# State-space layer with FFN: r*r sums moved among the squares of e, weight loads moved forward, new order at the head

**Profiler page.** One profiled execution on the slowest core, in us unless ns is written; L12 is line 12 of the kernel. 1 busy time (PEld: TensorE's weight loads), 2 busy tenths in 40 slices (PEclk: granted clock), 3 DMA queues, 4 the chain that ended last, 5 costly groups with the idle time before them and its releaser, 6 DMA issues.

```text
span 1271.2 us, 28226 instructions; the slowest of 8 cores (1259.5 to 1271.2 us)
## 1 busy us (share of the span) xinstructions
PE 924.7 (73%) x8754; PEld 584.4 (46%) x8913; DVE 1167.4 (92%) x615; ACT 988.4 (78%) x1711; POOL 959.5 (75%) x656
## 2 busy tenths in 40 slices
PE   4466666675698996765587997676689998878851
PEld 1344444444455654444454554444455555445431
DVE  1999999999999999999998899999999999999725
ACT  1577776777777899899777699999877798988444
POOL 1976767677996767889996577798997667799932
PEclk9588898989899998888899899888789999999976
DMA  7497778665569865443659875345649975567955
GB/s 111 92 150 130 135 115 148 110 115 102 121 114 192 177 140 75 59 119 80 158 102 154 167 161 91 64 82 125 136 91 169 166 146 107 100 142 154 167 101 158
DMA packets 336433, 159.67 MB, mean 126 GB/s; under 512 B 311216, under 2 KB 319632, under 8 KB 334496
## 3 DMA queue, kind: packets, MB, share of 16 engines
q1 hardware_dynamic: 325680, 133.32, 54.5%
q0 software_dynamic: 10608, 24.55, 11.7%
HBM read 83.29 MB, written 25.23 MB: 85 GB/s over the span
## 4 chain that ended last, share of the span: by engine, by line
DVE 27%; ACT 25%; issue 22%; POOL 7%; PE 6%; SPq 6%; DMA 5%; ACTq 1%; DVEq 0%; POOLq 0%
DVE h L1530 25%; ACT dae_x L1162 12%; ACT dae_x L1160 7%; POOL g L617 3%; SPq L485 3%; SPq L440 2%; POOL r_b L721 2%; DMA x_b<-xT 2%; PE pa L860 1%; PE pb L929 1%; DMA w_sl<-wbf 1%; DMA out<-r_b 1%; ACT delta L1143 1%; ACT delta L1149 1%; PE pa L1022 1%
## 5 line engine op out<-in xcount | busy, mean ns | idle before, releaser
L1530 DVE TENSOR_TENSOR_SCAN h<-dae_x,pa 128x1024 bf16<-128x1024 f32 x512 | 1120.4, 2263 | 28.4 <-PE pa L860 17.3
L617 POOL TENSOR_TENSOR g<-h,C_rep 128x1024 bf16<-128x1024 bf16 x320 | 678.0, 2126 | 215.0 <-DVE h L1530 207.9
L860 PE MATMUL pa<-diagB,uT 128*128 128x128 bf16 x4096 | 365.1, 232 | 239.4 <-DVE h L1530 228.0
L1160 ACT ACTIVATE dae_x<-delta,c_A 128x512 f32<-128x512 bf16 x512 | 367.1, 717 | 186.2 <-DVE h L1530 184.9
L860 PEld LDWEIGHTS pa<-diagB,uT 128*128 128x128 bf16 x4096 | 271.8, 103 | 416.4 <-issue 397.4
L1162 ACT ACTIVATE dae_x<-delta,c_A 128x511 f32<-128x511 bf16 x512 | 361.7, 707 | 0.0
L929 PE MATMUL pb<-r_b,w_sl 128*128 128x512 bf16 x746 | 194.0, 381 | 12.1 <-DMA w_sl<-wbf 10.9
L822 PE MATMUL pb<-g,eye_b 128*128 128x512 bf16 x318 | 131.2, 413 | 12.6 <-DVE h L1530 3.5
L839 PE MATMUL pb<-diagC,hT 128*128 128x128 bf16 x1536 | 129.4, 232 | 2.8 <-DMA hT<-h 2.6
L839 PEld LDWEIGHTS pb<-diagC,hT 128*128 128x128 bf16 x1536 | 107.8, 105 | 22.6 <-issue 10.2
L929 PEld LDWEIGHTS pb<-r_b,w_sl 128*128 128x128 bf16 x768 | 71.8, 98 | 85.8 <-issue 15.6
(11 more groups left out here) (175 smaller groups left out, 734.5 us busy)
## 6 DMA issues: line engine op xcount, KB each, us to landing
w_sl<-wbf SPq DMA_DIRECT2D x64, 512.0 KB, 4.3
x_b<-xT POOLq DMA_DIRECT2D x16, 512.0 KB, 8.6
wbf<-wsw POOLq DMA_DIRECT2D x16, 512.0 KB, 6.2
out<-r_b SPq DMA_DIRECT2D x8, 1024.0 KB, 4.3
C_rep<-bcscr SPq DMA_DIRECT2D x20, 256.0 KB, 4.4
out<-r_b POOLq DMA_DIRECT2D x4, 1024.0 KB, 6.4
hT<-h SPq DMA_TRANSPOSE x192, 3.6
out<-diagB SPq DMA_DIRECT2D x4, 512.0 KB, 5.9
```

Source lines behind the costliest of these rows:

```text
L617: e.tensor_tensor(s.g[:, g % NG, :, :], s.h[:, p, :, :], s.C_rep[:, GP.index(p), :, :], ALU.mult).then_inc(S["cmul"], 1)
L860: mm = e.matmul(s.ps_b[:, k % 2, n, tb * 128:(tb + 1) * 128], s.uT[:, j % 3, tb, :], s.diagB[:, p, tb, n, :], start=True, stop=True, skip_ ...
L1160: e.activation(s.dae_x[:, k % 3, 0, :], s.delta[:, j % 3, :], AF.Exp, scale=s.c_A[:, n:n + 1])
L1530: e.tensor_tensor_scan(s.h[:, p, :, :].rearrange("p n t -> p (n t)"), s.dae_x[:, k % 3, :, :].rearrange("p n t -> p (n t)"), s.ps_b[:, k % ...
```

**Old kernel.**

| what | value |
|---|---|
| median of 3 runs (lowest to highest) | 1273.83 us (1272.97 to 1273.92) |
| profiled execution, its own time | 1272.74 us |
| its span, slowest core | 1271.2 us |
| spans of the 8 cores | 1259.5 to 1271.2 us |
| granted TensorE clock, cores | 0.892 to 0.911 |
| VectorE busy | 1167.4 us (92%) |
| ScalarE busy | 988.4 us (78%) |
| GpSimd busy | 959.5 us (75%) |
| TensorE matmul busy | 924.7 us (73%) |

**Reference program.**

```python
def reference(x, x_proj_w, dt_proj_w, dt_proj_b, A_log, D_param, weight, scale):
    # x: (8, 2048, 2048)
    x_dbl = einsum('bld,kd->blk', x, x_proj_w)          # 128 + 16 + 16
    delta = softplus(x_dbl[..., :128] @ dt_proj_w.T + dt_proj_b)
    B, C = x_dbl[..., 128:144], x_dbl[..., 144:]
    # state[t] = exp(delta * -exp(A_log)) * state[t-1] + delta * B * x
    # y[t] = sum over the 16 states of state[t] * C[t]
    x = layernorm(x + y + x * D_param)
    e = (x @ weight) * scale                            # 2048 x 2048, ternary
    v = max(norm(e), 1e-7)
    e = e * tanh(v) / (v + 1e-7)
    e = e * min(0.99 / max(norm(e), 1e-7), 1)
    return layernorm(x + e)
```

**Modification.** In the tail, the four sums of r*r of the last chunk stand behind the squares of e tiles 5, 7, 9 and 11, not ahead of those of tiles 0, 2, 4 and 6; the variance of r is computed after e tile 14, not 9; and the column sums trail the FFN tiles by 3, not 2. Six of the 16 remaining weight tiles (before: two) are loaded by the sync queue within the steps of the last chunk, into free slots of r_b and e_k; the other ten go to w_sl and diagB. At the head, u of the first two tiles is computed by GpSimd (before: VectorE), x_proj_w is loaded in quarters between the quarters of x, the last quarter of x in two parts, two of three C diagonals are made after steps 1 and 3, and the second transpose of u is issued after the C_rep loads.

```diff
@@ -64,7 +64,7 @@
 S_V2 = 82
 RT_LAST = (120, 121, 121, 123, 123, 125, 125)
-S_WR = 100
+S_WR = (100, 103, 106, 109, 112, 115)
 S_R2 = (89, 98, 107, 116)
 FFN_STEP = 5
@@ -95,7 +95,9 @@
              "ffs", "mean2", "two", "mm", "q1", "q", "arg", "nmr")
 AROWS_LAST = ("lv", "v", "w", "lnq", "rq")
-ST_LAG = 2
+ST_LAG = 3
+SRR_LAST = (5, 7, 9, 11)
 AROWS = ("lnve", "rs2", "lv", "v", "w", "ld", "rd", "lo", "ro")
@@ -162,20 +164,29 @@
     return P_FFN - (-sum(PART[:kt + 1]) // P_STEP)
-def rest_at(kt):
-    return sum(NDT - PART[q] for q in range(4, kt))
+def rest_places():
+    sizes = [("r", 40), ("e", 8), ("w0", 16), ("w1", 16), ("d", 128)]
+    places, i, at = [], 0, 0
+    for kt in range(NKT):
+        n = NDT - PART[kt]
+        while at + n > sizes[i][1]:
+            i, at = i + 1, 0
+        places.append((sizes[i][0], at))
+        at += n
+    return places
+REST = rest_places()
+N_EARLY = sum(where in ("r", "e") for where, at in REST)
 def mean_last(dt):
     return max(107 + dt, NP * dt + 17)
-def tile_u(j):
-    return ("u_h", j + 1) if j < 2 else ("u", j - 1)
 def gth(k):
@@ -299,28 +310,19 @@
         return {0: 16, 1: 18, 2: 20, 3: 22, 4: 0, 5: 2, 6: 4, 7: 6, 8: 8,
                 11: 10, 14: 12}[kt]
+    def w_rest_in(s, kt):
+        where, at = REST[kt]
+        flat = {"r": s.r_b[:, 12:22, :].rearrange("p s t -> p (s t)"),
+                "e": s.e_k[:].rearrange("p s t -> p (s t)"),
+                "w0": s.w_sl[:, 0, :, :].rearrange("p d k -> p (d k)"),
+                "w1": s.w_sl[:, 1, :, :].rearrange("p d k -> p (d k)"),
+                "d": s.diagB[:].rearrange("p k b n t -> p (k b n t)")}[where]
+        return flat[:, at * 128:(at + NDT - PART[kt]) * 128].rearrange(
+            "p (d k) -> p d k", k=128)
     def w_rest(s, kt, dt):
-        if kt >= 4:
-            q = (rest_at(kt) + dt - PART[kt]) * 128
-            return s.diagB[:].rearrange("p k b n t -> p (k b n t)"
-                                        )[:, q:q + 128]
-        if kt >= 2:
-            return s.w_sl[:, kt % 2, dt, :]
-        q = 12 + 4 * kt + dt // 4
-        return s.r_b[:, q, dt % 4 * 128:dt % 4 * 128 + 128]
-    def w_rest_in(s, kt):
-        n = PART[kt]
-        if kt >= 4:
-            q = rest_at(kt) * 128
-            return s.diagB[:].rearrange("p k b n t -> p (k b n t)")[
-                :, q:q + (NDT - n) * 128].rearrange("p (d k) -> p d k", k=128)
-        if kt >= 2:
-            return s.w_sl[:, kt % 2, n:NDT, :]
-        q = 12 + 4 * kt
-        return s.r_b[:, q:q + 4, :].rearrange("p s (d k) -> p (s d) k", k=128
-                                              )[:, n:NDT, :]
+        return s.w_rest_in(kt)[:, dt - PART[kt], :]
     def e_last(s, kt):
@@ -347,9 +349,9 @@
             e.dma_start(out=out[:], in_=in_).then_inc(S["const_in"], 16)
         s.sync_bc(e, 0)
         s.sync_ut(e, 0)
-        s.sync_ut(e, 1)
         for p in GP:
             s.sync_crep(e, 0, p)
+        s.sync_ut(e, 1)
         for k in range(NK):
             c, st = divmod(k, STEPS)
             j, p = divmod(k, NP)
@@ -362,9 +364,9 @@
                 if c == LAST and st == (part_done(kt - 2) if kt >= 2 else
                                         kt_done(kt + NKT - 2)):
                     s.load_w(e, NCH * NKT + kt)
-            if c == LAST and st == S_WR:
-                s.load_w_rest(e, 0)
-                s.load_w_rest(e, 1)
+            for kt in range(N_EARLY):
+                if c == LAST and st == S_WR[kt]:
+                    s.load_w_rest(e, kt)
             if k < NK and p - 1 in TP:
                 s.sync_ht(e, j, TP.index(p - 1))
             if p == 3 and 2 <= j + 1 < NJ:
@@ -470,7 +472,7 @@
     def sync_ut(s, e, j):
         S = s.sem
-        e.wait_ge(S[tile_u(j)[0]], tile_u(j)[1])
+        e.wait_ge(S["u"], j + 1)
         if j >= 3:
             e.wait_ge(S["b_mm"], (j - 2) * NP)
         e.dma_start_transpose(out=s.uT[:, j % 3, :, :],
@@ -503,35 +505,46 @@
     def load_w_rest(s, e, kt):
         S = s.sem
-        if kt < 2:
+        where = REST[kt][0]
+        if where == "r":
             e.wait_ge(S["ffn_mm"], NCH * NKT)
             e.wait_ge(S["rt_in"], LAST * NDT * 16)
-        elif kt < 4:
-            e.wait_ge(S["part_mm"], NKT - 3 + kt)
+        elif where == "e":
+            e.wait_ge(S["et0"], LAST * NKT // 2 * 16)
+            e.wait_ge(S["et1"], LAST * NKT // 2 * 16)
+        elif where == "d":
+            e.wait_ge(S["b_mm"], NK)
         else:
-            e.wait_ge(S["b_mm"], NK)
+            e.wait_ge(S["part_mm"], NKT - 1 if where == "w0" else NKT)
         e.dma_start(out=s.w_rest_in(kt), in_=s.wbf_d[kt, :, PART[kt]:NDT, :]
-                    ).then_inc(S["wr%d" % kt if kt < 2 else "wl%d" % kt], 16)
+                    ).then_inc(S["wr%d" % kt], 16)
     def gpsimd_program(s, e):
         S = s.sem
-        e.dma_start(out=s.c_xpw[:], in_=s.xpw_d).then_inc(S["xpw_in"], 16)
         for q in range(4):
+            e.dma_start(out=s.c_xpw[:, q * 4:q * 4 + 4, :],
+                        in_=s.xpw_d[:, q * 4:q * 4 + 4, :]
+                        ).then_inc(S["xpw%d" % q], 16)
             s.gpsimd_x(e, 0, q)
         e.dma_start(out=s.c_dtw[:], in_=s.dtw_d).then_inc(S["dtw_in"], 16)
-        for p in range(NH, NP):
+        s.tile_u(e, 0)
+        for p in range(NH, 5):
             s.diag_b(e, 0, p, S["diag"])
-        for w in range(NTP):
-            s.diag_c(e, 0, w)
+        s.tile_u(e, 1)
+        for p in range(5, NP):
+            s.diag_b(e, 0, p, S["diag"])
+        s.diag_c(e, 0, 0)
         for k in range(NK):
             c, st = divmod(k, STEPS)
             j, p = divmod(k, NP)
             if k > 0 and (k - 1) % NP in GP:
                 s.gpsimd_cmul(e, k - 1)
+            if k in (2, 4):
+                s.diag_c(e, 0, k // 2)
             if p == 4 and j + 2 < NJ:
-                s.tile_u(e, j + 2, S["u"])
+                s.tile_u(e, j + 2)
             if p == 6 and NDT <= j + 2 < NJ:
                 s.gpsimd_carry(e, j + 2)
             for g in range(NKT):
@@ -556,7 +569,7 @@
             if hit and hit[0] == LAST - 1:
                 s.gpsimd_norm(e, hit[1])
         s.gpsimd_cmul(e, NK - 1)
-        for kt in range(2, NKT):
+        for kt in range(N_EARLY, NKT):
             s.load_w_rest(e, kt)
         for kt in range(NKT):
             s.gpsimd_prod(e, kt)
@@ -575,14 +588,17 @@
         S = s.sem
         if c * 4 + q >= 6:
             e.wait_ge(S["d_mm"], (c * 4 + q - 6) * 4 + 4)
-        j = c * NDT + q * 4
+        j = (c * NDT + q * 4) % 24
         xin = s.xT_d.rearrange("(dt p) l -> p dt l", p=128)[
             :, q * 4:q * 4 + 4, c * TL:(c + 1) * TL]
-        e.dma_start(out=s.x_b[:, j % 24:j % 24 + 4, :], in_=xin
+        n = 2 if c == 0 and q == 3 else 4
+        e.dma_start(out=s.x_b[:, j:j + n, :], in_=xin[:, 0:n, :]
                     ).then_inc(S["xq%d" % q], 16)
-    def tile_u(s, e, j, done):
+        if n < 4:
+            e.dma_start(out=s.x_b[:, j + n:j + 4, :], in_=xin[:, n:4, :]
+                        ).then_inc(S["xh"], 16)
+    def tile_u(s, e, j):
         S = s.sem
         c, dt = divmod(j, NDT)
         e.wait_ge(S["sp_ln"], j + 1)
@@ -591,7 +607,7 @@
         if j >= 2:
             e.wait_ge(S["ut%d" % ((j - 2) % 3)], ((j - 2) // 3 + 1) * 16)
         e.tensor_tensor(s.u_b[:, j % 2, :], s.delta[:, j % 3, :],
-                        s.x_slot(j), ALU.mult).then_inc(done, 1)
+                        s.x_slot(j), ALU.mult).then_inc(S["u"], 1)
     def gpsimd_carry(s, e, j):
@@ -744,10 +760,12 @@
     def tensor_program(s, e):
         S = s.sem
-        e.wait_ge(S["xpw_in"], 16)
         for dt in range(NDT):
             if dt % 4 == 0:
+                e.wait_ge(S["xpw%d" % (dt // 4)], 16)
                 e.wait_ge(S["xq%d" % (dt // 4)], 16)
+            if dt == 14:
+                e.wait_ge(S["xh"], 16)
             s.bc_mm(e, 0, dt)
             s.du_mm(e, 0, dt, s.ps_f(0))
         e.wait_ge(S["dtw_in"], 16)
@@ -986,7 +1004,7 @@
         for kt in range(2, NKT):
             s.ffn_rest(e, kt, PART[kt], NDT)
             s.ffn_mean(e, kt)
-            if kt == 2:
+            if kt == ST_LAG:
                 e.wait_ge(S["mrow_ev"], NCH)
                 e.matmul(s.ps_st, s.eye_b[:], s.zero_b[:], start=True,
                          stop=False, skip_group_check=True)
@@ -1017,7 +1035,7 @@
                 e.wait_ge(S["part_ev"], NKT - 1 + kt)
             elif kt >= 6:
                 e.wait_ge(S["e_ev_v"], kt - 5)
-            e.wait_ge(S["wr%d" % kt if kt < 2 else "wl%d" % kt], 16)
+            e.wait_ge(S["wr%d" % kt], 16)
         for dt in range(first, end):
             e.matmul(s.ps_late(kt), s.w_rest(kt, dt),
                      s.r_b[:, (LAST * NDT + dt) % NR, :],
@@ -1095,13 +1113,13 @@
         s.scalar_mean(e, LAST)
         s.scalar_mrow(e, LAST)
         for kt in range(NKT):
-            if kt < 2 * NTB and kt % 2 == 0:
-                s.scalar_srr(e, LAST, kt // 2)
```

(16 more changed lines are left out.)

**Outcome.** Faster: a run takes 1.5% less time than it did.

The changed kernel takes 1253.80 us (median of 4 runs, 1252.41 to 1256.37) against 1273.83 us before: ratio 0.985, interval [0.9835, 0.9865], 20 us less. The forecast was 1258.0 us, between 1253.0 and 1265.5.

The account below looks back on a forecast made before the run. VectorE's scans set the pace between head and tail, so gains come at the ends: tail 12 us net plus head 4.5, less 0.5 for waits, is 16 us, giving 1258.0 us, between 1253.0 and 1265.5.

Parts of the forecast that it names:

- The stall: Tail: TensorE stands 14.18 us for squares of e queued on ScalarE behind the first r*r sum; reordering removes this.
- The clock after the stall: Tail, TensorE: seven matmuls after the stall took 3.15 us, a later seven 1.67; without the gap 1.5 us goes too.
- What is given back in the tail: Tail: about 3.7 us lost from 15.7 gross, as four sums of 1.91 us fit between squares and variance moves near the end.
- The early weight loads: Tail: first three weight loads of tiles 3 to 8 land during the scans, so TensorE can go on at once.
- The charge of 0.5 us: Between the scans: four more weight loads among the scans' transposes cost 0.5 us in waits.
- VectorE's queue at the head: Head: u of two tiles holds VectorE 4.17 us before its diagonals; on GpSimd, the first scan starts 3.9 us earlier.
- The split loads: Head: last quarter of x in two parts lets about half of eight products run before the last bytes, gaining 1.1 us.
- The way to a slower kernel: Tail wholly at lower clock: about 80 matmuls give back 17 us, ending near 1277 us; chance of slower 0.02.

**Why the prediction was right, and where its terms were off.**

The forecast was 16 us less and the measured change 20 us less (ratio 0.985), inside the stated range, though only 0.8 us above its lower end. The main cause is the order of work on ScalarE behind the last scan. Moving only the four r*r sums of the changed kernel back ahead of the squares of e made its tail (last scan to first use of the column sums) 45.7 us long instead of 34.7, and its ratio to the kernel before 0.9934 instead of 0.985, which is 10.7 us. The other 4.5 us of the tail's 15.5 us come with the early weight loads, the column sums 3 tiles behind, and the later variance.

- **The stall.** The forecast said that TensorE's 14.18 us of waiting in the tail came from squares of e queued behind an r*r sum that waits for transposed r, and that the reorder removes it. Right: the longest wait for a square is now 0.5 us. The 14.18 us were those of the slowest core; the median of the eight was 13.1 us.
- **The clock after the stall.** It counted 1.5 us for seven matmuls that took 3.15 us after the gap instead of 1.67. Right: that stretch ran at a granted clock of 0.50 before, and the tail after runs at 1.00. With the sums put back ahead, the same seven took 3.14 us.
- **What is given back in the tail: the term that was mis-sized.** It took 3.7 us off for the sums that still have to fit between squares and for the variance, now close to the end. The tail shrank by 15.5 us, not 12, so next to nothing was given back. The sums of r*r cost nothing between the squares: in the chain of waits of the slowest core before, only the first of the four appears, at the end of the stall, and after it none does; the chain runs along TensorE from the last products of y to the last FFN tiles. The variance holds VectorE, with a tile of e behind it, for as long as it did before. The chain before has these pieces (start us, us, what), 2.3 us from the variance to e tile 10:

```profile
1236.70 0.15 DVE tok L1428
1236.85 0.09 DVE tok L1431
...
1237.04 1.14 DVE tok L1434
...
1238.99 0.76 DVE C_rep L1414
```

  and the chain after has the same ones, twelve microseconds earlier in the span and again 2.3 us long, ahead of e tile 15:

```profile
1224.60 0.10 DVE tok L1444
...
1224.75 0.18 DVE tok L1447
...
1225.02 1.05 DVE tok L1450
...
1226.90 0.76 DVE C_rep L1430
```

  A cost that only changes its place on the chain is no loss.
- **The early weight loads.** The forecast let them start tiles 3 to 8 in time and charged 0.5 us for crowding the scans. They do help, but in another way: with two early tiles instead of six the tail was 36.9 us, not 34.7, and TensorE's lost time was a wait for squares (4.59 us in one core), not for weights. ScalarE's first r*r sum began 21.3 us after the last scan instead of 17.7. The same shift stands between the two kernels with the old order of sums: 20.4 us with two early tiles, 17.0 with six, and tails of 50.1 and 45.7 us (the second also has the lag of 3 and the late variance). So with six early tiles r comes through sooner; that the loads shared the DMA engines with the transposes of r is the likely reason, not one that a run isolated. The charge of 0.5 us can't be told: from first to last scan the medians were 1152.4 to 1156.4 us with two early tiles and 1153.9 to 1158.0 with six.
- **What limits the tail now.** The single cores of the four kernels with the new order and the column sums 3 tiles behind tell it. Where the first r*r sum starts within 19 us of the last scan, the tail is 34.7 to 35.1 us whatever r does. Where it starts 19.5 to 21.4 us after it, the tail is that start plus 15.66 us in nine of ten cores, and where it starts later still, the start plus 16.7 to 18 us. So r is again the limit as soon as it comes later than about 19 us, and with six early tiles it came sooner in most cores. With the old order the tail was the same start plus 28 to 30.5 us in every core.
- **VectorE's queue at the head: the size right, partly by luck.** u of two tiles ahead of the diagonals was said to cost 3.9 us, since the scan would start when two diagonals of 5.76 us end. From the copy of B and C to the first scan it is 13.0 us before and 9.4 after, and 13.1 with u put back on VectorE, so the queue is the cause and is worth 3.6 us. But two things that the forecast did not have nearly cancel: the diagonals took 3.32 us, 2.44 less, and VectorE then stood 2.90 us for products that wait for the transposed u, now made by GpSimd. With the new head alone the kernel was 0.29% faster, [0.10%, 0.48%], so the gain passes through to the end.
- **The split loads.** They were to give 1.1 us. The copy came 0.8 us sooner in the median, but undoing the split gave no clear answer in the time, and among kernels with the same split the copy moved by 1.6 us. Single cores show both a gain and a loss: where TensorE waited between the two parts, the copy followed the second part by 1.1 us, not 2.4; but in 11 of 48 cores some of the last eight products ran 0.54 us apart instead of 0.32, as they never did with the part in one piece. The net term is not shown.
- **The way to a slower kernel.** A tail wholly at the lower clock did not happen: TensorE was busy 19.43 of 20 us there, at 1.00.

The sum by stages is 15.5 + 3.6 + 0.8 us for tail, head and copy and 1.0 us for the rest behind the column sums, less 1.9 us between the scans: 19.0 us in the medians of the cores (single medians need not add up exactly), against 20 us measured. The last two are smaller than the scatter between kernels with identical code there.

**What to carry to other kernels.**

When an engine stands in a tail, look for an instruction that it does not need, queued on another engine ahead of one that it does need; moving it a few places back was worth 11 us here and cost no work. Then look for the next limit: here a few microseconds more delay of the transposed r bring it back. Before taking a cost off a gain, find out whether it already stands on the chain of the kernel before. And moving a transfer out of a crowded stretch may pay through another one that then lands sooner (argued here, not isolated), so look at all transfers there, not only at the one that was moved.

**What the runs showed of the hardware.**

- An elementwise product on GpSimd of 128x512 took 2.03 us while VectorE made its diagonals and 1.15 us beside a scan; on VectorE two such products took 4.17 us beside GpSimd's diagonals. VectorE's own two diagonals took 5.76 us when GpSimd was already at its own, and 3.32 us in each of eight cores when VectorE began first, beside GpSimd's u and, for the last 1.1 us, its first diagonal. The Trainium skill ("SBUF — State Buffer", "Who interferes with whom") states that a VectorE instruction with two SBUF inputs contends with a GpSimd instruction that reads SBUF, under an exclusive lock, and that issue order decides who blocks. The trace agrees in that the one that began first was the less touched, and that u ended 0.57 to 0.58 us after the middle of VectorE's two diagonals in each of the eight cores, however long it ran (1.66 to 2.03 us). It does not show u wholly held until VectorE's first diagonal ended, since the 1.15 us of its second run would not fit behind.
- After 14.18 us without work TensorE came back at the 1.2 GHz level and needed 3.15 us for seven matmuls that then took 1.67 us. So a stall costs more than its length, here 1.5 us. A stall of 4.59 us did the same: five matmuls took 2.29 us, not 1.24. At the head six products ran 0.54 us apart instead of 0.32 shortly after a wait of 1.81 us.
